# Adding the gathered rows to the picked rows by an identity matmul in PSUM instead of on VectorE

**Profiler page.** The page is one execution under the profiler, slowest core; times in us unless marked ns, Lnnn a source line. Parts: engine busy times, 40 slices in busy tenths (PEclk is TensorE's granted clock), DMA queues, the critical chain, the costliest instruction groups (busy, mean ns, idle before and its releaser), DMA issues.

```text
span 2905.4 us, 51480 instructions
## 1 busy us (share of the span) xinstructions
PE 1963.4 (68%) x9382; PEld 1205.6 (41%) x9382; DVE 2105.1 (72%) x7954; ACT 996.7 (34%) x2818; POOL 1899.8 (65%) x1661
## 2 busy tenths in 40 slices
PE   3566667676766767567667677676665777767666
PEld 1233344343334334234334343343433555555555
DVE  4677777777777776577777777777777556677776
ACT  1333333333333333333333333333333222333233
POOL 5477777777777775277777777777776334454443
PEclk8777777768677777887776777867778888888888
DMA  2455555555555553455555555555554111111120
GB/s 81 163 154 151 152 152 151 151 150 150 151 150 152 152 151 100 149 151 151 152 151 151 152 151 151 152 152 151 152 152 129 46 53 78 66 73 73 63 89 30
DMA packets 219102, 372.51 MB, mean 128 GB/s; under 512 B 71182, under 2 KB 139634, under 8 KB 215922
## 3 DMA queue, kind: packets, MB, share of 16 engines
q0 software_dynamic: 75264, 205.62, 25.5%
q1 hardware_dynamic: 143783, 166.23, 18.3%
HBM read 313.28 MB, written 58.39 MB: 128 GB/s over the span
## 4 chain that ended last, share of the span: by engine, by line
POOL 32%; issue 28%; DVE 14%; PE 12%; DMA 6%; ACT 4%; SPq 2%; DVEq 1%; POOLq 1%; ACTq 0%
POOL arena L553 32%; PE psum_main L1354 5%; DVE arena L1086 3%; DMA arena<-A_tab,idx_st 3%; DVE arena L1110 2%; DMA idx_st<-in_idx 2%; PE scat L1379 2%; DVE arena L907 2%; PE psum_main L1368 2%; ACT arena L713 1%; DVE kept L1101 1%; ACT arena L648 1%; DVE arena L947 1%; DVE junk L924 1%; DVE hot_d L946 1%
## 5 line engine op out<-in xcount | busy, mean ns | idle before, releaser
L553 POOL DMA_INDIRECT arena<-A_tab,idx_st x1568 | 1563.0, 997 | 553.5 <-issue 453.1
L1230 PE MATMUL scat<-arena,oh 128*42 128x129 f32 x3136 | 670.6, 389 | 73.7 <-ACT arena L648 72.5
L1219 PE MATMUL psum_main<-bwin,oht 126*128 126x256 bf16 x1568 | 320.3, 315 | 581.9 <-DVE arena L907 507.0
L907 DVE TENSOR_TENSOR arena<-arena,psum_main 128x512 f32<-128x512 f32 x784 | 534.9, 682 | 228.8 <-DMA arena<-A_tab,idx_st 228.4
L1230 PEld LDWEIGHTS scat<-arena,oh 128*42 128x42 f32 x3136 | 494.9, 172 | 236.6 <-issue 199.5
L648 ACT ACTIVATE arena<-arena 128x128 f32<-128x128 f32 x1568 | 500.8, 390 | 36.2
L589 POOL TENSOR_SCALAR arena<-arena 125x896 bf16<-125x896 f32 (+1 forms) x50 | 279.5, 5603 | 351.9 <-DMA arena<-C_tab 345.7
L643 ACT ACTIVATE arena<-lg,attb 128x4 f32<-128x4 f32 x392 | 117.9, 301 | 888.2 <-DVE junk L924 888.2
L1219 PEld LDWEIGHTS psum_main<-bwin,oht 126*128 126x128 bf16 x1568 | 111.0, 104 | 735.9 <-DVE arena L907 639.5
L947 DVE TENSOR_SCALAR arena<-iota_c,keys 128x392 bf16<-128x392 bf16 x1176 | 394.1, 335 | 0.0
L924 DVE SCALAR_TENSOR_TENSOR junk<-arena,psum_main 128x128 bf16<-128x128 f32 x1568 | 383.5, 281 | 6.9
(11 more groups left out here) (203 smaller groups left out, 1884.5 us busy)
## 6 DMA issues: line engine op xcount, KB each, us to landing
rel_row<-rel_tab SPq DMA_DIRECT2D x196, 252.0 KB
C_tab<-csb SPq DMA_DIRECT2D x196, 196.0 KB, 2.0
arena<-C_tab SPq DMA_DIRECT2D x25, 1531.2 KB
arena<-A_tab,idx_st POOLq DMA_INDIRECT x1568
bwin<-B_tab SPq DMA_DIRECT2D x588, 21.0 KB
B_tab<-arena SPq DMA_DIRECT2D x52, 192.0 KB, 1.9
A_tab<-arena SPq DMA_DIRECT2D x52, 128.0 KB, 1.7
idx_st<-in_idx SPq DMA_DIRECT2D x196, 4.0 KB
```

Of the source, the lines that this page charges most:

```text
L553: gp.indirect_dma_start(arow[:, u, t, :], None, A_tab, bass.IndirectOffsetOnAxis(ap=idx_st[:, u, t:t + 1], axis=0)).then_inc(gathered[u][t ...
L907: v_.tensor_tensor(pre[:, u, 2 * q:2 * q + 2, :], arow[:, u, 2 * q:2 * q + 2, :], bg[q], ALU.add).then_inc(added[u][q], 1)
L1219: ins = mm(bank[q][:, place:place + 2 * D], oht[:, u, t * P:(t + 1) * P], bwin[:, u, :], start=True, stop=True)
L1230: ins = mm(scat[u][0:WIN, 0:D + 1], oh[:, u, t, :], relu[:, u, t, :], start=(t == 0), stop=(t == TG - 1))
```

**Old kernel.**

- median of 3 runs: 2901.27 us (2899.4 to 2901.62)
- profiled execution, own time: 2907.19 us
- its span: 2905.4 us
- busy: PE / PEld: 1963.4 us (68%) / 1205.6 us (41%)
- busy: DVE / ACT / POOL: 2105.1 us (72%) / 996.7 us (34%) / 1899.8 us (65%)
- mean granted TensorE clock: 0.774 of full speed
- chain of waits, by engine: POOL 32%, issue 28%, DVE 14%, PE 12%, DMA 6%, ACT 4%
- stretches of the two message passes: about 170 to 1085 us and 1160 to 2175 us

**Computes.**

```python
h = x
for _ in range(2):
    edge_feat = concat([h[src], h[dst]])                     # E x 2D
    messages  = relu(edge_feat @ msg_W1 + msg_b1) @ msg_W2 + msg_b2
    att       = sigmoid(relu(edge_feat @ att_W1 + att_b1) @ att_W2 + att_b2)
    agg       = segment_sum(messages * att, dst, N)
    h = mlp2(concat([h, agg])) + h + relu(mean(x) @ glb_W + glb_b)
x = layernorm(x + h)
x = layernorm(x + attention_layer(x, src, dst))
```

**Patch.** The identity matmul accumulates `arow` onto the picked rows in PSUM (`start=False`), so `pre` is now the PSUM bank itself and has one copy instead of two. Dot products and relu read PSUM, the attention weights are read from SBUF. TensorE may overwrite a bank once the relu of the previous group has read it. TensorE's order within a group changes from rows 0 to 3, scatter, counts, turn to rows 0, 1, scatter, counts, rows 2, turn, rows 3.

```diff
-        pre = part(2 * TG * 2 * D).rearrange("p (u t d) -> p u t d", u=2, t=TG)
...
-        bg = [bank[k].rearrange("p (t n) -> p t n", t=2) for k in range(4)]
-        attw_ps = bank[4][:, 0:D]
+        pre = [bank[k].rearrange("p (t n) -> p t n", t=2) for k in range(PAIRS)]
...
-                        sp.wait_ge(picked[u][PAIRS - 1], n)
+                        sp.wait_ge(added[u][PAIRS - 1], n + 1)
...
-                        ins = nc.scalar.activation(relu[:, u, t, 0:D], pre[:, u, t, 0:D], ACT.Relu,
+                        ins = nc.scalar.activation(relu[:, u, t, 0:D], pre[t // 2][:, t % 2, 0:D], ACT.Relu,
...
-                def add(u, n, q):
-                    v.wait_ge(picked[u][q], n)
-                    v.wait_ge(gathered[u][q], n * 32)
-                    v_.tensor_tensor(pre[:, u, 2 * q:2 * q + 2, :], arow[:, u, 2 * q:2 * q + 2, :], bg[q],
-                                     ALU.add).then_inc(added[u][q], 1)
...
-                        ins = v_.scalar_tensor_tensor(out=junk[:, t, :], in0=pre[:, u, t, D:2 * D], scalar=0.0,
-                                                      in1=attw_ps, op0=ALU.max, op1=ALU.mult,
+                        ins = v_.scalar_tensor_tensor(out=junk[:, t, :], in0=pre[q][:, t % 2, D:2 * D], scalar=0.0,
+                                                      in1=attw[:, :], op0=ALU.max, op1=ALU.mult,
...
-                    pe.wait_ge(added[1 - u][q], m + 1)
+                    pe.wait_ge(relu_ready[1 - u][q // 2], m + 1)
+                    pe.nop(nofuse=True)
                     for t in (2 * q, 2 * q + 1):
-                        place = (t % 2) * 2 * D
-                        ins = mm(bank[q][:, place:place + 2 * D], oht[:, u, t * P:(t + 1) * P], bwin[:, u, :],
-                                 start=True, stop=True)
-                    ins.then_inc(picked[u][q], 1)
+                        mm(pre[q][:, t % 2, :], oht[:, u, t * P:(t + 1) * P], bwin[:, u, :], start=True, stop=False)
+                        if t % 2 == 0:
+                            pe.wait_ge(gathered[u][q], n * 32)
+                            pe.nop(nofuse=True)
+                        ins = mm(pre[q][:, t % 2, :], ident[:, :], arow[:, u, t, :], start=False, stop=True)
+                    ins.then_inc(added[u][q], 1)
...
-                    for q in range(PAIRS):
-                        rows(u, n, m, q)
+                    rows(u, n, m, 0)
+                    rows(u, n, m, 1)
                     if prev:
                         scatter(1 - u, m)
                         counts(g - 1, 1 - u, m)
+                    rows(u, n, m, 2)
+                    if prev:
                         turn_sums(1 - u, m)
+                    rows(u, n, m, 3)
```

More of the change, by code:

```diff
@@ L159, in part @@
             return arena[:, at - size:at]
-        pre = part(2 * TG * 2 * D).rearrange("p (u t d) -> p u t d", u=2, t=TG)
         arow = part(2 * TG * 2 * D).rearrange("p (u t d) -> p u t d", u=2, t=TG)
+        hot_s = part(CT * LO).bitcast(BF16).rearrange("p (u t n) -> p u t n", u=2, t=CT)
         edge_key = part(2 * TPAD).rearrange("p (t k) -> p t k", k=2)
-        hot_s = part(CT * LO).bitcast(BF16).rearrange("p (u t n) -> p u t n", u=2, t=CT)
         relu = part(2 * TG * (D + 1)).rearrange("p (u t d) -> p u t d", u=2, t=TG)
@@ L245, in build @@
         rel_out, rel_ld, pick_ready = sem("rel_out"), sems("rel_ld", 2), sems("pick_ready", 2)
-        gathered, picked, added = (sems(n, 2, PAIRS) for n in ("gathered", "picked", "added"))
+        gathered, added = (sems(n, 2, PAIRS) for n in ("gathered", "added"))
         dotted, weighed, relu_ready = (sems(n, 2, 2) for n in ("dotted", "weighed", "relu_ready"))
@@ L762, in _ @@
             v_.memset(eps_c[:, :], EPS).then_inc(const_done, 1)
-            for one in added[0] + added[1] + hot_used + [count_copied]:
+            for one in added[0] + added[1] + relu_ready[0] + relu_ready[1] + hot_used + [count_copied]:
                 v.sem_inc(one, 1)
@@ L952, in step @@
                     u = s % 2
-                    add(u, n, 0)
                     if nxt:
@@ L956, in step @@
                     dot(u, n, 0)
-                    add(u, n, 1)
                     scatter_hot(g, u)
                     dot(u, n, 1)
-                    add(u, n, 2)
                     if prev:
@@ L963, in step @@
                     dot(u, n, 2)
-                    add(u, n, 3)
                     dot(u, n, 3)
                     count_hot(g, u, n)
-                v_.tensor_copy(attw_ps, attw[:, :])
                 v.wait_ge(base_ready, p + 1)
@@ L1227, in scatter @@
                         if t % 4 == 0:
-                            pe.wait_ge(relu_ready[u][t // 4], n)
+                            pe.wait_ge(relu_ready[u][t // 4], n + 1)
                             pe.nop(nofuse=True)
```

**Estimate beforehand.** GpSimd's gather issues were taken to bound the two message passes, 196 groups at 10.4 us giving 2043 of 2901 us. The sum 2901 - 0 + 0 gave no change, 2900 us, range 2868 to 2985.

**Effect.** Slower: a run takes 1.1% more time than it did.

| | before | after |
|---|---|---|
| median | 2901.44 us (4 runs, 2899.4 to 2903.5) | 2932.11 us (4 runs, 2926.87 to 2943.36) |
| ratio | | 1.0111, 95% interval 1.008 to 1.0142 |
| profiled execution, own time / span | 2907.19 / 2905.4 us | 2943.36 / 2941.5 us |
| busy PE / DVE / POOL | 1963.4 / 2105.1 / 1899.8 us | 2328.4 / 1635.2 / 1894.8 us |
| mean granted TensorE clock | 0.774 | 0.901 |

The change made the kernel slower by 31 us, 1.1%. The profiled execution of after is the slowest of its four; its trace shows 36 us more than that of before.

What follows compares the result with a forecast made beforehand.

Steps and rivals of the forecast that it cites:

- Slower by over 0.2%: Whole kernel: outcome given a chance of 0.40, beside 0.33 for faster by over 0.2% and 0.27 for within 0.2%.
- TensorE may lag by more than a group before GpSimd stops: Message passes: the gathered rows have two buffers, so TensorE's lag should not stop GpSimd's fetches; no time was added.
- 2901 - 0 + 0: Whole kernel: the 2901 us before, nothing won by removing VectorE's adds, nothing lost, GpSimd still setting the pace.
- GpSimd's fetches bound the passes, and VectorE's adds lie off their path: Message passes: 1.303 us a fetch, 2043 of 2901 us; the removed adds, 2.7 us a group, lie off the fetch chain.
- a new alignment: GpSimd's fetches: their mean might move by 10 to 20 ns, worth 15 to 30 us either way.
- a fuller TensorE mostly holds 2.4 GHz: TensorE's clock: it fell to 0.50 after idling and rose with continuous work, so more work should mostly keep 2.4 GHz.
- TensorE's work a group: TensorE, per group of eight fetches: 9.3 to 10.2 us at full clock, some 16 us at half clock.
- The way to the other side: TensorE sets the pace through serial-order stalls or half-clock stretches; 11 us a group gives about 3020 us; no own chance.

**Why the prediction was wrong.**

The forecast was no change, 2900 us with a range of 2868 to 2985. The kernel became slower by 1.1%, to 2932 us: inside the range, but clear of the noise and not what was forecast. "Slower by over 0.2%" had been given a chance of 0.40, more than either other outcome, so the doubt was better placed than the forecast.

**What made it slower.** The time went into idle stretches of GpSimd, whose gather fetches set the pace of the message passes: 48.5 us of gaps beyond the usual 0.30 us between fetches, against 1.3 us before. Nearly all are waits for the 4 KB load of the next group's gather indices: the trace names that load for 41.3 of the 46.4 us in gaps over 0.6 us. SyncE issues that load right behind the store of earlier edge counts and so waits for them. TensorE now makes those counts behind matmuls that wait for gathered rows, and SyncE's longest wait for them grew from 6.0 to 10.4 us (300 to 1000 us of the execution). With only the store moved one group later the gaps shrank to 0.8 us and the time from 2932 to 2894 us. With only scatter and counts moved ahead of the second pair of rows they shrank to 4.9 us, and the time to 2854 us; 33 of these 78 us are shorter fetches. Both moves also took away most of TensorE's long waits for gathered rows (70 of over 2.0 us in the changed kernel, then 7 and 4). So they show the path and that its order matters, but not how much of the lateness is the stall itself and how much the queue.

**The step that failed** was the sentence that TensorE may lag by more than a group before GpSimd stops, since the gathered rows have two buffers. It looked at the rows' buffers alone. GpSimd depends on TensorE by a second path, counts, copy, store, index load, and that path had 7.6 us between the issue of the load and the first fetch that needs it. After the change it was 5.7 us in the median and 3.6 us at the tenth percentile, with a load that took 3.0 and 3.8 us to land where it was followed back. The sum "2901 - 0 + 0" therefore lacked a term of 47 us in the profiled execution.

**Right: GpSimd's fetches bound the passes, and VectorE's adds lie off their path.** VectorE lost 470 us of busy time, and the passes did not become shorter for it. The prediction also said that removing the adds should not shorten the fetches, and that a new alignment might move their mean by 10 to 20 ns. The mean went from 997 to 993 ns, but that is a net of two effects: 22 fetches of 1.5 us and more appeared, of which the kernel before has none and which hold 13.4 us beyond the usual 0.946 us, and the others hold 20 us less beyond it. Whether that is the missing adds or the alignment no run separates. The alignment was taken too small: the fastest kernel (2854 us) has a mean of 971 ns, 26 ns less than before.

**Right in direction, too rosy in its use: a fuller TensorE mostly holds 2.4 GHz.** The mean granted clock in the passes rose from 0.74 and 0.75 to 0.93 and 0.91. But in the gap followed back it fell to 0.50 after TensorE had worked 0.16 us in 3 us, waiting for rows. For 194 groups the clock was read over the 8 us that end 2 us before GpSimd's last fetch of the group before ends. In 86 groups it was 0.95 or less there, and they have 34 gaps over 0.6 us before their first fetch, with 44.3 us beyond 0.30 us each; the 108 others have one, of 0.98 us. Those 34 groups are also among the 95 that have a wait of TensorE for rows of over 2.0 us in the 11 us that end at the same point; the 20 of the 95 whose clock was above 0.95 have no gap. So it takes a long wait, and the half clock behind it seems to be what tips a group over. That is read from this coincidence and from one chain followed back; no run held the clock up by itself.

The rise of the mean clock with a fuller TensorE agrees with the Trainium skill, "TensorE: Matmul & The Clock Gate", Part 1, which says that the throttled state is the default and activity releases it.

**Mis-sized, without harm to the sum: TensorE's work a group.** The estimate was 9.3 to 10.2 us at full clock. In one group of the changed kernel without waits, from the end of one scatter at 806.7 us to the start of the next at 812.68, plus 1.97 us for that scatter, it was 7.95 us. The added matmuls by themselves cost nothing: with eight of them a group in the kernel before, adding zeros and waiting for nothing, it took 2902.28 us against 2902.33. The changed kernel with the wait and without the matmuls took 2894.19 us, with 12.3 us of gaps. Only both together made 48.5 us.

**The way to the other side** was named as TensorE becoming the pacemaker, 3020 us. TensorE's stalls in its serial order and the half-clock stretches stand at the start of both gaps that were followed back, but TensorE did not set the pace: with the store of the counts moved and TensorE's work unchanged no gap over 0.35 us was left. What reached GpSimd was a late index load, and it cost 31 us where that forecast had 119.

**What to carry to other kernels.**

Before work is moved to an engine that executes in order, list everything behind the new wait that another engine needs, down to small stores and loads on a DMA queue which is itself in order; two buffers for the data prove nothing about a path that doesn't go through them. Measure the reserve of such a path as the time from the issue of a load to its first use, and not only whether anybody waits for it now. Here the reserve could be had back in two ways, by a store issued after the load instead of before it, or by putting the results that others wait for ahead of matmuls that wait for data.

**What the runs showed of the hardware that was not expected.**

The length of a fetch depends on what VectorE does beside it, and where the fetches fall beside it can be worth as much as the whole change: moving scatter and counts ahead of the second pair of rows leaves VectorE's instructions as they are, and the fetches became 33 us shorter in sum (9 us of it are 15 fewer fetches of 1.5 us and more). The median fetch takes 0.947 us. In 400 to 800 us of the kernel before, 37 of the 38 fetches that overlap the bf16 one-hot from SBUF to SBUF (`oht`) took over 0.98 us, 1.078 us in the mean, and 32 of 43 that overlap the other one (`oh`); none of the 38 beside the merge that reads PSUM did. In that fastest kernel (2854 us) the fetches beside `oht` took 1.003 us in the mean in the same stretch, at another alignment, and the mean of all went to 971 ns: 40 us less than before over 1568 fetches.

The Trainium skill, "GPSIMD Engine Reference", section 1 (Specifications), says that GpSimd's SBUF interfaces are shared with VectorE and contend with its instructions in a two-port mode or with two SBUF inputs; the lengths above agree with that. Why one alignment costs less than another is not told there, and no run here isolates it.

Some fetches' rows land late, 4.82 us after the fetch began in two places that were followed back (627.71 and 795.89 us). What delays them no run isolates, but a coincidence stands out: of TensorE's 70 waits of over 2.0 us for gathered rows in the changed kernel, 67 ended 2.5 to 5.6 us after SyncE had issued the 252 KB load of `rel_row`, which follows the index load once in about 10 us. In the two places it was issued at 627.37 and 795.52 us. In the kernel before VectorE waited for the rows, 1.2 us at most in 300 to 1000 us; TensorE after waited up to 3.3 us.
